# A mixture-of-experts layer whose GpSimd experts are written out, with a second sum for the even experts

## The chip, the cores and the metric

The kernel runs on one core of a Trainium2 chip. The metric is the time of one execution on the device in microseconds (us), the median of several runs. Three runs of the kernel before gave 634.71, 634.94 and 642.0 us, so the median is 634.94 us. The profiled execution took 636.36 us.

## The reference

```python
# x: (4, 512, 512) = 2048 tokens of 512 channels; E = 32 experts, H = 256, K = 4, CAP = 256
r = _L0_cond_ref(x, side, side, w, u, cond)        # forward and backward decayed scans over the tokens
x = x + _L0_ffn_ref(r, gate_w, bias_corr, up_w, down_w, shared_up_w, shared_down_w)

# _L0_ffn_ref, cut:
scores = sigmoid(flat @ gate_w.T)
topk_idx, topk_w = route_tokens(scores, bias_corr)      # 4 experts of 32 for each token
xe = zeros((E, CAP, D)).at[e_flat, pos].set(flat[tok], mode='drop')   # at most 256 tokens an expert
h = relu2(einsum('ecd,ehd->ech', xe, up_w))
ye = einsum('ech,edh->ecd', h, down_w)
routed = sum over the 4 experts of a token of weight * ye
shared = relu2(hidden @ shared_up_w.T) @ shared_down_w.T
return routed + shared
```

A token's result is therefore a sum of its own row, the shared expert and four routed experts. A token occurs at most once in one expert's list, but may occur in the lists of any two experts.

## The kernel before, in words

All of it is float32, with each matmul done as three passes over a high and a low part. The program is written engine by engine, with semaphores by hand; no scheduler moves anything.

**First part (0 to about 315 us).** Four batches of 512 tokens run through the scans on VectorE, the router and the shared expert. Each finished row, with its 32 routing weights behind it, goes to `token_rows` in HBM (2176 bytes a row); x plus the shared expert goes to `out`. `out` has 256 spare rows behind the 2048 (slots of an expert's list that hold no token point there). Line 321 zeroes these spare rows by one transfer of 512 KB out of `hq` ("h_square"); the first `Square` of the shared expert, which overwrites `hq`, waits for that store on ScalarE (lines 622 to 624).

**Second part (about 315 us to the end).** 32 experts, each in this order:

- SyncE loads the expert's two weight matrices (512 KB each), four experts ahead.
- GpSimd copies the expert's two columns of row numbers out of `t_gather` into `gather_index` (line 1176), waits for the copy, and issues two indirect gathers of 128 rows each (line 1189). Gathers are numbered by expert, g(e) below. g(e) also waits until g(e-2) has landed, since the two share an index buffer, and until TensorE has transposed the rows of e-4, whose place it takes.
- TensorE in step e transposes the rows of expert e+1 (line 466), computes the up product of e, then the down product of e-1. ScalarE and VectorE split everything in high and low parts.
- ScalarE scales the result by the routing weight into `y` (line 719), which has room for two experts.
- GpSimd copies two columns of `t_scatter` into `scatter_index`, and issues two indirect DMAs of 128 rows that add `y` into `out` (line 1200), a(e) below. Since two experts may add to the same row, a(e) is issued only when a(e-1) has landed (line 1195). Nothing but the addresses differs between these DMAs; each is 256 KB in rows of 2048 bytes.

GpSimd's order of issue is g(e+3), then a(e-1), for each e (`step`, line 1215). It is written as a loop of four experts a turn with the first and last experts outside it (`turns`, line 254).

Of the kernel before, what the change touches and what calls it, by code (L numbers as in the profile page):

```python
# [6 lines left out]
FP = mybir.dt.float32  # L7
FR = mybir.dt.float32r
F16 = mybir.dt.float16
I32 = mybir.dt.int32  # L10
# [5 lines left out]
B, T, C = 4, 512, 512  # L16
NTOK = B * T
# [4 lines left out]
CAP = 256  # L22
SCALE = 2.5
P = 128
# [9 lines left out]
KLIM = 30.0  # L34
EXP_KLIM = 10686474581524.463
RAW = 4


def adaln_moe_kernel(nc, xT, kT, xrow, cond, wdec, ubon, gateT, bias, upT, downT, supT, sdownT, out):
    rows = nc.dram_tensor("token_rows", [NTOK, ROW], FP, kind="Internal").ap()  # L40

    ctx = ExitStack()
    with ctx:
        def sb(name, shape, dt=FP):
            return ctx.enter_context(nc.sbuf_tensor(name, shape, dt))

        def sem(name):
            return ctx.enter_context(nc.semaphore(name))
# [95 lines left out]
        blkbig = nb.rearrange("p (g b e) -> p g b e", g=NG, e=EL)  # L144
        dblk = db[:, 2 * NS * E:2 * NS * E + NG * SB].rearrange("p (g b) -> p g b", g=NG)
        lsel = oa[:, 0, :, :].rearrange("p g (a b) -> p g a b", a=8)
        gi = sb("gather_index", [P, 2, NS], I32)
        si = sb("scatter_index", [P, 2, NS], I32)
        wx = sb("slot_weight", [P, RAW, NS])


# [35 lines left out]
        s_esq, s_ehh, s_ehl = sem("s_e_square"), sem("s_e_hi"), sem("s_e_lo")  # L187
        s_yd, s_y = sem("s_y_done"), sem("s_y_scaled")
        s_sc = [sem("s_scattered0"), sem("s_scattered1")]
        s_ix = sem("s_index_copied")  # L190

        s_go = sem("s_indirect_may_go")

        NT = B * NC
        EARLY = len(acc)
# [58 lines left out]
        def turns(eng, step):  # L254

            for e in range(-1, PER):
                step(e, e // PER, e % PER)
            with eng.Fori(1, E // PER - 1) as i:
                for u in range(PER):
                    step(i * PER + u, i, u)  # L260
            for e in range(E - PER, E + 1):
                step(e, e // PER, e % PER)

        def has(e, d):

            return not isinstance(e, int) or 0 <= e + d < E
# [5 lines left out]
        def _(sp):  # L272
# [37 lines left out]
            for s in range(B + 1):  # L310
                for c in range(NC):
                    n = NC * s + c + 3
                    if n < NT:
                        load_tile(n)
                    if s >= 2 and c == 1:
                        results_of(s - 2)
                    for q in LOAD_AT.get(n - 3, ()):
                        load_stage(q)
                if s == 0:
                    sp.wait_ge(s_zero, 1)  # L320
                    sp.dma_start(out[NTOK:NTOK + CAP, :].rearrange("(h p) c -> p h c", h=NS),
                                 hq[:, :, :]).then_inc(s_zst, 16)
                if s >= 1:
                    rows_of_x(s - 1)
                    if s == B:
                        results_of(s - 1)
                if s == B - 1:
                    sp.wait_ge(s_flat, NT)
                    for x in (0, 1):
                        sp.wait_ge(s_rowd[x], 16 * NI * B // 2)  # L330
                    for e in range(RAW):
                        sp.dma_start(raw[:, e, 0:UPW], upT[e]).then_inc(s_raw[e], 16)
                        sp.dma_start(raw[:, e, UPW:UPW + DNW], downT[e]).then_inc(s_raw[e], 16)


            with sp.Fori(1, E // RAW) as i:
                for u in range(RAW):
                    sp.wait_ge(s_upl, i * RAW + (u - RAW + 1))
                    sp.dma_start(raw[:, u, 0:UPW], upT[bass.ds(i * RAW + u, 1)].rearrange("o p n -> (o p) n")).then_inc(s_raw[u], 16)
                    sp.wait_ge(s_dnl, i * RAW + (u - RAW + 1))  # L340
                    sp.dma_start(raw[:, u, UPW:UPW + DNW], downT[bass.ds(i * RAW + u, 1)].rearrange("o p n -> (o p) n")).then_inc(s_raw[u], 16)


        @block.tensor
# [201 lines left out]
        def _(act):  # L546
# [61 lines left out]
            def post(J):  # L608
# [11 lines left out]
                    act.wait_ge(s_free, m + 1)  # L620
                wait(act, s_hl, J - 1)
                if J == 0:
                    act.wait_ge(s_zst, 16)
                act.activation(hq[:, J % 2, :], relu, ACT.Square).then_inc(s_sq, 1)
                act.wait_ge(s_sq, J + 1)
                if J >= 3:
# [497 lines left out]
        def _(pl):  # L1124
# [42 lines left out]
                                 pattern=[[P // NS, NS], [8, 8]], channel_multiplier=-1))  # L1167
            seq(pl.tensor_tensor(low[:, :], low8[:, 0, :], low8[:, 1, :], ALU.add))
            pl.sem_inc(s_cst, 1)
            base = n[0]  # L1170
            pl.memset(hq[:, :, :], 0.0).then_inc(s_zero, 1)
            for b in range(B):
                store_weights(b)

            def copy_index(dst, src, at, count):
                pl.tensor_copy(dst, src[:, bass.ds(at, NS)]).then_inc(s_ix, 1)  # L1176
                pl.wait_ge(s_ix, count)

            def gather(e, i, u, count):

                if not (isinstance(e, int) and e < RAW):
                    pl.wait_ge(s_tr, 2 * (e - RAW) + 2)
                    pl.wait_ge(s_wx, e - RAW + 1)
                if not (isinstance(e, int) and e < 2):
                    pl.wait_ge(s_xg[(u - 2) % RAW], (i + (u - 2) // RAW + 1) * 32)
                copy_index(gi[:, u % 2, :], tgat, e * NS, count)
                pl.sem_inc(s_go, 1)
                for h in range(NS):
                    pl.indirect_dma_start(xe[:, u, h, :], None, rows[:, :],  # L1189
                                          bass.IndirectOffsetOnAxis(ap=gi[:, u % 2, h:h + 1], axis=0)).then_inc(s_xg[u], 16)  # L1190

            def add_result(e, i, u, count):

                if not (isinstance(e, int) and e < 1):
                    pl.wait_ge(s_sc[(u - 1) % 2], (2 * (i + (u - 1) // PER) + ((u - 1) % PER) // 2 + 1) * 32)
                copy_index(si[:, u % 2, :], tscat, e * NS, count)
                for h in range(NS):
                    pl.wait_ge(s_y, 2 * e + h + 1)
                    pl.sem_inc(s_go, 1)
                    pl.indirect_dma_start(out[:, :], bass.IndirectOffsetOnAxis(ap=si[:, u % 2, h:h + 1], axis=0),  # L1200
                                          yb[:, 2 * (u % 2) + h, :], None, compute_op=ALU.add).then_inc(s_sc[u % 2], 16)

            pl.wait_ge(s_tab, 1)
            pl.wait_ge(s_flo, NT)
# [1 line left out]
            for x in (0, 1):  # L1206
                pl.wait_ge(s_rowd[x], 16 * NI * B // 2)
            for e in range(RAW - 1):
                gather(e, 0, e, base + e + 1)
            for i in range(NI):  # L1210
                pl.wait_ge(s_out[i], 16 * B)
            pl.wait_ge(s_zst, 16)


            def step(e, i, u):
                if isinstance(e, int):
                    done = base + RAW - 1 + max(0, min(e, E - 3)) + max(0, e - 1)
                else:
                    done = e * 2 + (base + 2)
                if has(e, 3) and not (isinstance(e, int) and e < 0):  # L1220
                    gather(e + 3, i + (u + 3) // PER, (u + 3) % PER, done + 1)
                    done = done + 1
                if has(e, -1):
                    add_result(e - 1, i + (u - 1) // PER, (u - 1) % PER, done + 1)

            turns(pl, step)
            for x in (0, 1):
                pl.wait_ge(s_sc[x], 32 * E // 2)


# [32 lines left out]
```

## Time and profile before

| | |
|---|---|
| median of three runs | 634.94 us |
| profiled execution, its own time | 636.36 us |
| its span, first to last instruction | 634.6 us |
| TensorE busy | 461.1 us (73%) |
| VectorE busy | 418.4 us (66%) |
| ScalarE busy | 348.3 us (55%) |
| GpSimd busy | 209.0 us (33%) |
| mean granted TensorE clock | 0.890 |
| moved by DMA | 94.79 MB, 149 GB/s over the span |

The span is the profiled execution from its first to its last instruction; the execution's own time is 1.8 us more. The 16 DMA engines' busy share is given as one mean number: at 1.00 every engine has a packet in hand all the time (a little over 1.00 is possible, as packets overlap). "Landing" is the time from the issue of a DMA to its completion on its semaphore.

### The profile page before, as it was taken

How to read it: one execution, taken by the hardware profiler on the slowest of the kernel's cores; microseconds unless marked ns; L12 is line 12 of the kernel's file. 1: busy time of each engine (PE TensorE's matmuls, PEld its weight loads, DVE VectorE, ACT ScalarE, POOL GpSimd, SP SyncE). 2: the span in 40 equal slices, each digit the busy share in tenths (PEclk: the TensorE clock that was granted, in tenths of full speed). 3: DMA queues.
4: the chain of work that ended last, by engine and by line, in shares of the span. 5: the costliest groups of instructions: out<-in, count | busy, mean ns of one | idle time of the engine just before them, and what ended most of it. 6: DMA issues, size and time to landing. Idle time of an engine off the chain costs nothing.

```text
span 634.6 us, 8023 instructions
## 1 busy us (share of the span) xinstructions
PE 461.1 (73%) x2428; PEld 384.2 (61%) x2428; DVE 418.4 (66%) x763; ACT 348.3 (55%) x520; POOL 209.0 (33%) x223
## 2 busy tenths in 40 slices
PE   0035938877798779899998667877876779669940
PEld 0023725655685557678887666766775768659830
DVE  6999699996999798955387354454644654554600
ACT  5655727735674746344377466464844665566620
POOL 3000000000000000000445476667656766676542
PEclk9997988968799889999999789788977899889975
DMA  8312112322123300074489888899989889987654
GB/s 266 106 63 73 60 54 94 122 98 85 38 99 123 110 5 1 34 279 157 106 292 235 222 189 232 192 246 246 206 209 251 198 219 235 246 205 159 92 65 61
DMA packets 37370, 94.79 MB, mean 149 GB/s; under 512 B 5024, under 2 KB 5152, under 8 KB 37344
## 3 DMA queue, kind: packets, MB, share of 16 engines
q0 software_dynamic: 14464, 34.87, 29.4%
q1 hardware_dynamic: 20288, 55.33, 25.0%
q10 hardware_dynamic: 2592, 4.28, 1.9%
q8 instruction: 12, 0.20, 0.1%
q14 instruction: 14, 0.11, 0.1%
HBM read 68.51 MB, written 25.95 MB: 149 GB/s over the span
## 4 chain that ended last, share of the span: by engine, by line
DVE 28%; DMA 23%; PE 22%; issue 13%; POOL 6%; ACT 5%; SPq 1%; POOLq 1%; DVEq 0%; ACTq 0%
DMA out_rows<-y,scatter_index 15%; PE bank L348 7%; PE bank L349 6%; PE bank L350 6%; DMA flat_or_gathered<-token_rows,gather_index 6%; DVE work L836 5%; DVE work L839 4%; POOL out_rows L1200 4%; DVE work L788 3%; PE bank L466 2%; DVE h_lo L881 2%; DVE work L852 2%; DVE work L843 2%; DMA work<-kT 1%; DVE parts L876 1%
## 5 line engine op out<-in xcount | busy, mean ns | idle before, releaser
L1200 POOL DMA_INDIRECT out_rows<-y,scatter_index x64 | 108.9, 1702 | 39.1 <-ACT y L719 14.8
L1127 POOL DMA_DIRECT2D token_rows<-r_weight x4 | 3.3, 824 | 275.8 <-DVE r_weight L993 275.8
L466 PE MATMUL bank<-ident,flat_or_gathered 128*128 128x128 f32 x256 | 42.7, 321 | 58.3 <-DMA flat_or_gathered<-token_rows,gather_index 57.8
L1189 POOL DMA_INDIRECT flat_or_gathered<-token_rows,gather_index x64 | 68.9, 1076 | 37.0 <-POOL gather_index L1176 26.8
L466 PEld LDWEIGHTS bank<-ident,flat_or_gathered 128*128 128x128 f32 x256 | 35.0, 165 | 67.9 <-issue 63.9
L1080 DVE TENSOR_TENSOR parts<-work,parts 128x1024 fp32r<-128x1024 f32 x32 | 39.4, 1230 | 55.0 <-ACT parts L680 55.0
L348 PE MATMUL bank<-shared_down,h_hi 128*128 128x512 f32 x128 | 53.8, 420 | 23.1 <-DVE h_lo L881 23.1
L719 ACT ACTIVATE y<-bank,slot_weight 128x512 f32<-128x512 f32 x64 | 43.7, 688 | 36.1 <-PE bank L350 19.1
L348 PE MATMUL bank<-parts,shared_up 128*128 128x512 f32 x128 | 55.4, 432 | 10.0 <-ACT h_relu L619 7.5
L349 PE MATMUL bank<-parts,shared_up 128*128 128x512 f32 x128 | 53.6, 419 | 0.0
L350 PE MATMUL bank<-parts,shared_up 128*128 128x512 f32 x128 | 53.4, 417 | 0.0
L348 PE MATMUL bank<-parts,h_hi 128*128 128x512 f32 x128 | 50.8, 397 | 2.5 <-ACT y L719 2.5
L349 PE MATMUL bank<-shared_down,h_hi 128*128 128x512 f32 x128 | 52.3, 408 | 0.0
L350 PE MATMUL bank<-shared_down,h_lo 128*128 128x512 f32 x128 | 52.1, 407 | 0.0
L349 PE MATMUL bank<-parts,h_hi 128*128 128x512 f32 x128 | 50.9, 397 | 0.0
L350 PE MATMUL bank<-parts,h_lo 128*128 128x512 f32 x128 | 50.5, 395 | 0.0
L1092 DVE CAST h_hi<-h_square 128x512 fp32r<-128x512 f32 x32 | 14.8, 464 | 52.9 <-PE bank L350 49.8
L701 ACT ACTIVATE h_relu<-bank 128x512 f32<-128x512 f32 x32 | 19.1, 598 | 53.1 <-PE bank L350 53.1
L348 PE MATMUL bank<-parts,gate_hi 128*32 128x512 f32 x16 | 8.0, 500 | 53.0 <-DVE parts L876 53.0
L348 PEld LDWEIGHTS bank<-shared_down,h_hi 128*128 128x128 f32 x128 | 25.5, 200 | 31.3 <-DVE h_lo L881 26.0
L348 PE MATMUL bank<-shared_up,parts 128*128 128x256 f32 x128 | 41.9, 327 | 0.0
L1085 DVE TENSOR_TENSOR parts<-work,parts 128x1024 fp32r<-128x1024 f32 x32 | 39.0, 1220 | 2.0 <-ACT parts L685 2.0
(174 smaller groups left out, 1328.7 us busy)
## 6 DMA issues: line engine op xcount, KB each, us to landing
work<-upT SPq DMA_DIRECT2D x32, 512.0 KB, 6.5
work<-downT SPq DMA_DIRECT2D x32, 512.0 KB, 5.6
work<-kT SPq DMA_DIRECT2D x16, 256.0 KB, 3.1
work<-xT SPq DMA_DIRECT2D x16, 256.0 KB, 3.8
token_rows<-rows_out ACTq DMA_DIRECT2D x16, 256.0 KB, 2.0
y<-xrow SPq DMA_DIRECT2D x16, 256.0 KB, 4.7
out_rows<-y SPq DMA_DIRECT2D x16, 256.0 KB, 3.5
y<-sdownT SPq DMA_DIRECT2D x4, 512.0 KB, 5.2
```

Source lines behind the costliest of these rows:

```text
L348: pe.matmul(dst, lhs[0], rhs[0], start=first, stop=False)
L349: pe.matmul(dst, lhs[0], rhs[1], start=False, stop=False)
L350: return pe.matmul(dst, lhs[1], rhs[0], start=False, stop=last)
L466: ins = pe.transpose(tbank[n][:, o:o + P], xe[:, u, h, c * P:(c + 1) * P], ident[:, :])
L701: act.activation(hr[:, :], ring[u % 2][:, :], ACT.Relu).then_inc(s_free, 1)
L719: act.activation(yb[:, 2 * (u % 2) + h, :], ybank[h][:, :], ACT.Copy, scale=wx[:, u, h:h + 1]).then_inc(s_y, 1)
L836: return dve.tensor_tensor_scan(dst, decay(n), src, 0.0, ALU.mult, ALU.add)
L839: return link(dve.tensor_tensor_scan(x[:, ::-1], decay(n), x[:, ::-1], 0.0, ALU.mult, ALU.add))
L1080: dve.tensor_tensor(parts[u % 2][:, 1, 0:UPW], raw[:, u, 0:UPW], parts[u % 2][:, 0, 0:UPW].bitcast(FP), ALU.subtract).then_inc(s_upl, 1)
L1085: dve.tensor_tensor(parts[u % 2][:, 1, UPW:UPW + DNW], raw[:, u, UPW:UPW + DNW], parts[u % 2][:, 0, UPW:UPW + DNW].bitcast(FP), ALU.subtra ...
L1189: pl.indirect_dma_start(xe[:, u, h, :], None, rows[:, :], bass.IndirectOffsetOnAxis(ap=gi[:, u % 2, h:h + 1], axis=0)).then_inc(s_xg[u], 16)
L1200: pl.indirect_dma_start(out[:, :], bass.IndirectOffsetOnAxis(ap=si[:, u % 2, h:h + 1], axis=0), yb[:, 2 * (u % 2) + h, :], None, compute_o ...
```

## The change

GpSimd's experts are written out one by one, without the loop. The index copies are gone: the DMAs read their row numbers straight from `t_gather` and `t_scatter`, and so g(e) no longer waits for g(e-2). A new HBM tensor `half_sum` takes the results of the even experts 0 to 28; the odd ones and expert 30 go to `out`. a(e) waits for a(e-2), the last one on the same tensor; a(30) waits for a(29), and a(31) for a(30). `half_sum` (2304 rows) is zeroed by nine more stores of 512 KB on SyncE's queue behind the one that was there, and ScalarE's wait before it overwrites `hq` now counts all ten. At the end SyncE, once a(28) has landed, loads the 2048 rows of `half_sum` into `shared_down` in two DMAs of 2 MB, and GpSimd, once all results have landed, adds them into `out` by two accumulating DMAs of 2 MB in pieces of 8192 bytes.

```diff
 def adaln_moe_kernel(nc, xT, kT, xrow, cond, wdec, ubon, gateT, bias, upT, downT, supT, sdownT, out):
     rows = nc.dram_tensor("token_rows", [NTOK, ROW], FP, kind="Internal").ap()
+    half_sum = nc.dram_tensor("half_sum", [NTOK + CAP, C], FP, kind="Internal").ap()
...
+                    for q in range(NZ):
+                        sp.dma_start(half_sum[q * CAP:(q + 1) * CAP, :].rearrange("(h p) c -> p h c", h=NS),
+                                     hq[:, :, :]).then_inc(s_zst, 16)
...
+            sp.wait_ge(s_sc[0], 32 * (E // 2 - 1))
+            for x in (0, 1):
+                sp.dma_start(sdn[x][:, :, :].bitcast(FP),
+                             half_sum[x * NJ * P:(x + 1) * NJ * P, :].rearrange("(p j) c -> p j c", p=P)).then_inc(s_half, 16)
...
-                    act.wait_ge(s_zst, 16)
+                    act.wait_ge(s_zst, 16 * (1 + NZ))
...
-            def copy_index(dst, src, at, count):
-                pl.tensor_copy(dst, src[:, bass.ds(at, NS)]).then_inc(s_ix, 1)
-                pl.wait_ge(s_ix, count)
-
-            def gather(e, i, u, count):
-
-                if not (isinstance(e, int) and e < RAW):
+            def gather(e):
+
+                i, u = divmod(e, RAW)
+                if e >= RAW:
                     pl.wait_ge(s_tr, 2 * (e - RAW) + 2)
                     pl.wait_ge(s_wx, e - RAW + 1)
-                if not (isinstance(e, int) and e < 2):
-                    pl.wait_ge(s_xg[(u - 2) % RAW], (i + (u - 2) // RAW + 1) * 32)
-                copy_index(gi[:, u % 2, :], tgat, e * NS, count)
                 pl.sem_inc(s_go, 1)
                 for h in range(NS):
                     pl.indirect_dma_start(xe[:, u, h, :], None, rows[:, :],
-                                          bass.IndirectOffsetOnAxis(ap=gi[:, u % 2, h:h + 1], axis=0)).then_inc(s_xg[u], 16)
-
-            def add_result(e, i, u, count):
-
-                if not (isinstance(e, int) and e < 1):
-                    pl.wait_ge(s_sc[(u - 1) % 2], (2 * (i + (u - 1) // PER) + ((u - 1) % PER) // 2 + 1) * 32)
-                copy_index(si[:, u % 2, :], tscat, e * NS, count)
+                                          bass.IndirectOffsetOnAxis(ap=tgat[:, e * NS + h:e * NS + h + 1], axis=0)).then_inc(s_xg[u], 16)
+
+            def add_result(e):
+
+                x = e % 2
+                if e >= E - 2:
+                    pl.wait_ge(s_sc[1 - x], 32 * ((e + 1) // 2))
+                elif e >= 2:
+                    pl.wait_ge(s_sc[x], 32 * (e // 2))
+                dst = half_sum if x == 0 and e < E - 2 else out
                 for h in range(NS):
                     pl.wait_ge(s_y, 2 * e + h + 1)
                     pl.sem_inc(s_go, 1)
-                    pl.indirect_dma_start(out[:, :], bass.IndirectOffsetOnAxis(ap=si[:, u % 2, h:h + 1], axis=0),
-                                          yb[:, 2 * (u % 2) + h, :], None, compute_op=ALU.add).then_inc(s_sc[u % 2], 16)
+                    pl.indirect_dma_start(dst[:, :], bass.IndirectOffsetOnAxis(ap=tscat[:, e * NS + h:e * NS + h + 1], axis=0),
+                                          yb[:, 2 * x + h, :], None, compute_op=ALU.add).then_inc(s_sc[x], 16)
...
+            for e in range(E):
+                if e + RAW - 1 < E:
+                    gather(e + RAW - 1)
+                add_result(e)
             for x in (0, 1):
                 pl.wait_ge(s_sc[x], 32 * E // 2)
+            pl.wait_ge(s_half, 32)
+            for x in (0, 1):
+                pl.dma_start(out[x * NJ * P:(x + 1) * NJ * P, :].rearrange("(p j) c -> p j c", p=P),
+                             sdn[x][:, :, :].bitcast(FP), accum_op=ALU.add,
+                             max_dma_last_dim=8192).then_inc(s_whole, 16)
+            pl.wait_ge(s_whole, 32)
```

GpSimd's order before, from gather g(3) to a(1), the fourth gather and those behind it (`flat_or_gathered` holds the gathered rows):

```order
L1176 COPY gather_index<-t_gather 128x2
L1189 DMA flat_or_gathered<-token_rows,gather_index 128x544 x2
L1176 COPY gather_index<-t_gather 128x2
L1189 DMA flat_or_gathered<-token_rows,gather_index 128x544 x2
L1176 COPY scatter_index<-t_scatter 128x2
L1200 DMA out_rows<-y,scatter_index 2304x512 x2
L1176 COPY gather_index<-t_gather 128x2
L1189 DMA flat_or_gathered<-token_rows,gather_index 128x544 x2
L1176 COPY scatter_index<-t_scatter 128x2
L1200 DMA out_rows<-y,scatter_index 2304x512 x2
```

The same place after, from g(0) on (the first row holds g(0) to g(3)):

```order
L1191 DMA flat_or_gathered<-token_rows,t_gather 128x544 x8
L1205 DMA half_sum<-y,t_scatter 2304x512 x2
L1191 DMA flat_or_gathered<-token_rows,t_gather 128x544 x2
L1205 DMA out_rows<-y,t_scatter 2304x512 x2
L1191 DMA flat_or_gathered<-token_rows,t_gather 128x544 x2
L1205 DMA half_sum<-y,t_scatter 2304x512 x2
```

The copies are gone, results alternate between the two tensors, and g(e+3), which stood ahead of a(e-1), stands behind it: before the order was g(4), a(0), g(5), a(1), and now it is a(0), g(4), a(1), g(5).

SyncE's order after, where `hq` is stored (tile 6 of 16 of the scans; the row of nine is new):

```order
L278 DMA work<-kT 128x512
L281 DMA work<-xT 128x512
L322 DMA out_rows<-h_square 128x2x512
L325 DMA half_sum<-h_square 128x2x512 x9
L278 DMA work<-kT 128x512
L281 DMA work<-xT 128x512
L287 DMA y<-sdownT 128x1024
```

The loads of tile 7 and of one chunk of `sdownT` now stand behind nine more stores in SyncE's queue.

## Rows read from the trace of the kernel before

**Rows 1.** The page, section 1: busy time, share of the span, count.
```profile
PE 461.1 (73%) x2428; PEld 384.2 (61%) x2428; DVE 418.4 (66%) x763; ACT 348.3 (55%) x520; POOL 209.0 (33%) x223
```

**Rows 2.** Busy time by stretch: stretch, length, engines, granted clock, DMA share, GB/s.
```profile
345.00:585.00 240.00, 185.45 (x1102) 167.70 (x1101) 121.76 (x175) 137.35 (x198) 157.29 (x152) 0.87 0.89 217
591.00:634.60 43.60, 17.45 (x95) 14.47 (x93) 7.57 (x11) 10.87 (x16) 17.83 (x14) 0.73 0.50 67
```

**Rows 3.** The DMA view, 336 to 585 us: issues, count, us to landing.
```profile
flat_or_gathered<-token_rows,gather_index POOLq DMA_INDIRECT x52, 6.0
out_rows<-y,scatter_index POOLq DMA_INDIRECT x52, 5.4
```

**Rows 4.** Groups of GpSimd's instructions by line: the index copies, busy, mean ns, idle before.
```profile
L1176 POOL COPY gather_index<-t_gather 128x2 int32 (+1 forms) x32 | 28.8, 900 | 23.9 <-DVE t_scatter L1048 14.5 <-DMA out_rows<-y 9.4
L1176 POOL COPY scatter_index<-t_scatter 128x2 int32 (+1 forms) x32 | 8.5, 265 | 39.8 <-DMA out_rows<-y,scatter_index 39.7
```

**Rows 5.** The chain that ended last, 412 to 437 us: start, us, what.
```profile
414.74 6.65 DMA out_rows<-y,scatter_index
...
428.66 8.03 DMA flat_or_gathered<-token_rows,gather_index
```

**Rows 6.** Timeline of GpSimd: start, us, instruction, idle before it.
```profile
343.83 1.62 POOL L1200 DMA_INDIRECT out_rows<-y,scatter_index  x1 [0.86 <-ACT y L719]
...
440.49 1.62 POOL L1200 DMA_INDIRECT out_rows<-y,scatter_index  x1 [0.92 <-POOL scatter_index L1176]
442.42 1.58 POOL L1200 DMA_INDIRECT out_rows<-y,scatter_index  x1 [0.30 <-issue]
443.44 0.82 POOL L1176 COPY gather_index<-t_gather 128x2 int32 x1
445.10 1.03 POOL L1189 DMA_INDIRECT flat_or_gathered<-token_rows,gather_index  x1 [0.84 <-POOL gather_index L1176]
446.43 0.98 POOL L1189 DMA_INDIRECT flat_or_gathered<-token_rows,gather_index  x1 [0.30 <-issue]
...
591.23 1.71 POOL L1200 DMA_INDIRECT out_rows<-y,scatter_index  x1 [0.86 <-ACT y L719]
```

**Rows 7.** Timeline of GpSimd, the last two experts.
```profile
615.84 1.56 POOL L1200 DMA_INDIRECT out_rows<-y,scatter_index  x1 [0.82 <-ACT y L719]
...
622.65 0.18 POOL L1176 COPY scatter_index<-t_scatter 128x2 int32<-128x2 int32 x1 [3.39 <-DMA out_rows<-y,scatter_index]
```

**Rows 8.** Timeline of TensorE and ScalarE: starts of TensorE's steps, and a result.
```profile
436.92 1.51 PE L466 MATMUL bank<-ident,flat_or_gathered 128*128 128x128 f32 x8 [4.00 <-DMA flat_or_gathered<-token_rows,gather_index]
444.98 1.03 PE L466 MATMUL bank<-ident,flat_or_gathered 128*128 128x128 f32 x8
451.48 1.03 PE L466 MATMUL bank<-ident,flat_or_gathered 128*128 128x128 f32 x8
...
450.39 0.69 ACT L719 ACTIVATE y<-bank,slot_weight 128x512 f32<-128x512 f32 x1 [0.20 <-PE bank L350]
```

**Rows 9.** Busy time by stretch, as in group 2: inside one scatter, one expert's pair, plain loads.
```profile
626.50:627.50 1.00, 0.00 (x0) 0.00 (x0) 0.00 (x0) 0.00 (x0) 0.58 (x1) 0.50 1.05 182
618.00:622.00 4.00, 0.00 (x0) 0.00 (x0) 0.00 (x0) 0.00 (x0) 1.26 (x1) 0.50 0.96 124
12.00:14.00 2.00, 0.00 (x0) 0.00 (x0) 1.25 (x4) 1.40 (x2) 0.00 (x0) 1.00 1.02 414
```

**Rows 10.** The zero store: stretch, landing (DMA view), issue, and ScalarE behind it.
```profile
52.00:54.00 2.00, 1.50 (x7) 0.89 (x5) 2.00 (x4) 1.96 (x3) 0.00 (x0) 1.00 0.86 297
...
out_rows<-h_square SPq DMA_DIRECT2D x1, 512.0 KB, 4.3
...
50.66 0.43 SPq L321 DMA_DIRECT2D out_rows<-h_square  x1
...
70.47 0.62 ACT L624 ACTIVATE h_square<-onehot_a 128x512 f32<-128x512 f32 x1
...
72.79 1.04 ACT L606 ACTIVATE shared_down<-y 128x1024 fp32r<-128x1024 f32 x1
```

More of the change, by code:

```diff
@@ L36 @@
 RAW = 4
+NZ = (NTOK + CAP) // CAP
 def adaln_moe_kernel(nc, xT, kT, xrow, cond, wdec, ubon, gateT, bias, upT, downT, supT, sdownT, out):
     rows = nc.dram_tensor("token_rows", [NTOK, ROW], FP, kind="Internal").ap()
+    half_sum = nc.dram_tensor("half_sum", [NTOK + CAP, C], FP, kind="Internal").ap()
     ctx = ExitStack()
@@ L146, in adaln_moe_kernel @@
         lsel = oa[:, 0, :, :].rearrange("p g (a b) -> p g a b", a=8)
-        gi = sb("gather_index", [P, 2, NS], I32)
-        si = sb("scatter_index", [P, 2, NS], I32)
         wx = sb("slot_weight", [P, RAW, NS])
@@ L189, in adaln_moe_kernel @@
         s_sc = [sem("s_scattered0"), sem("s_scattered1")]
-        s_ix = sem("s_index_copied")
+        s_ix = sem("s_constant_made")
         s_go = sem("s_indirect_may_go")
+        s_half, s_whole = sem("s_half_sum_loaded"), sem("s_half_sum_added")
         NT = B * NC
@@ L1169, in _ @@
             pl.sem_inc(s_cst, 1)
-            base = n[0]
             pl.memset(hq[:, :, :], 0.0).then_inc(s_zero, 1)
@@ L1208, in _ @@
             for e in range(RAW - 1):
-                gather(e, 0, e, base + e + 1)
+                gather(e)
             for i in range(NI):
                 pl.wait_ge(s_out[i], 16 * B)
[L1212 to L1226, printed above, removed]
+            pl.wait_ge(s_zst, 16 * (1 + NZ))
+            for e in range(E):
+                if e + RAW - 1 < E:
+                    gather(e + RAW - 1)
+                add_result(e)
             for x in (0, 1):
                 pl.wait_ge(s_sc[x], 32 * E // 2)
+            pl.wait_ge(s_half, 32)
[4 more added lines that the diff above has]
+            pl.wait_ge(s_whole, 32)
 def kernel(**inputs):
```

## The prediction

> **What bounds the kernel now.** I read the busy line first: no engine is full over the span, TensorE has 73% [rows 1]. The change touches the experts' part, so I read that part alone. Between 345 and 585 us TensorE is busy 185 of 240 us and GpSimd 157, but the 16 DMA engines have a share of 0.89 [rows 2]. The pace comes from GpSimd's timeline: the first scatter of expert 1 is issued at 343.83 and that of expert 27 at 591.23 [rows 6], 247.4 us for 26 experts, 9.52 us each. One expert therefore keeps the DMA engines busy for 0.89 x 9.52 = 8.47 us. TensorE's step, from one block of transposes to the next, takes 6.50 us at its best (444.98 to 451.48) and 8.06 us when it starts after a wait (436.92 to 444.98) [rows 8].
>
> The chain of waits shows what alternates as the limit: a landing of a scatter (6.65 us), for which GpSimd holds back the next one, and behind that a gather that is issued late and takes 8.03 us to land, with TensorE waiting for it [rows 5]. So the pace is set by GpSimd's serial order of issue and landing, with a DMA system behind it that has 11% left. The change takes away the first; the second remains.
>
> **What the change removes.** The 64 index copies, 28.8 and 8.5 us in all, and a wait of about 0.84 to 0.92 us behind each [rows 4, 6]: about 2.9 us of GpSimd's time an expert, (28.8+8.5)/32 + 0.84 + 0.92. The wait for a(e-1) goes too. A scatter then starts as soon as its `y` is written. What is late next is the gather, because it now stands behind that scatter. I follow it through two TensorE steps. In the step that began at 444.98, `y` of the first half was started at 450.39 and written at 451.08 [rows 8], 6.1 us into the step. The first scatter of the pair is issued 0.1 us later; the second follows 1.93 us behind it (440.49, 442.42), 1.6 us later, when that scatter's issue of 1.58 us is over, the first gather can start (a copy of 0.82 and a wait of 0.84 stand there now), and 1.33 us after that the second (445.10, 446.43) [rows 6]. It lands after 6.0 us [rows 3], and TensorE starts 0.2 us later: 6.1 + 0.1 + 1.93 + 1.6 + 1.33 + 6.0 + 0.2 = 17.3 us. These rows belong to expert e+3, and TensorE wants them two steps on. Two steps thus take at least 17.3 us, 8.6 us an expert; with the slow step of 8.06 us in place of 6.50, 18.8 us, 9.4 an expert. The bound by DMA is 8.47. I take 9.05 us, near the middle of the gather's two bounds: the DMA share would be 0.94, and TensorE waits in nearly every step, so both step lengths will occur. Gain: 26 x (9.52 - 9.05) = 12.2 us. Between the first two experts 12.9 us pass now (3.4 over the pace, mostly a scatter that lands late); I take off 2. GpSimd's own work in the new loop is about 1.33 + 1.3 + 1.93 + 1.9 = 6.5 us an expert and stays below the pace. Writing the loop out changes nothing else that a row shows: cost nothing.
>
> **What it adds at the end.** The merge moves 4.19 MB through accumulating DMAs, and nothing covers it: it waits for a(31). For its rate there are these rows. A pair of scatters (0.52 MB, pieces of 2048 bytes) runs at 124 GB/s as a whole, but inside one, past the start of it, at 182 GB/s with the engines full, while plain loads run at 414 [rows 9]. Half of 414, as the destination has to be read as well, would be 207. The merge is two large DMAs of pieces four times as long, so the start of each counts little, and I take the middle of 182 and 207, 195 GB/s: 21.5 us. What a pair costs beside its data: 6.81 us from the first issue to the landing of both (615.84 to 622.65) [rows 7], less 0.52 MB / 124 = 4.2, is 2.6 us. Together **24.1 us**. Ends: 22.9 us at 207 GB/s, and 36.4 at 124 GB/s; below that only the plain rate, 12.7 us, which is a rival.
>
> The load of `half_sum` (4.19 MB, 10.1 us at 414 GB/s) starts when a(28) has landed, with a(29), a(30) and a(31) still to be done one behind the other. The stretch from 591 us has a DMA share of 0.50 [rows 2], so there is room for it. It slows a(29) and a(30) by some 2 us each. Against that, each of the last waits loses its copy and the 0.8 us behind it, and a(28) and a(29) overlap. I set the tail at nothing; bounds -4 to +4 us.
>
> **What it adds at the start.** Ten stores of 0.52 MB instead of one are issued from 50.66 on, and ScalarE first overwrites `hq` at 70.47 [rows 10]. The one store ran at 297 GB/s with a share of 0.86, 345 at full share [rows 10]. 5.24 MB at 345 is 15.2 us, at 297 17.7 us: with 1.5 us ahead of the first byte they are done at 67.4 to 69.9 us, just ahead of 70.47. Behind them stand tile 7 (which the code takes later than the next) and the chunk of `sdownT` that ScalarE takes at 72.79 [rows 10], 1.05 MB more, 3.0 to 3.5 us: 70.4 to 73.4. Cost nothing; its bounds are 0 and 4 us. If this cover is gone, each us is lost in full, since VectorE waits for that `Square` by way of ScalarE.
>
> **Sum.** 636.4 (the profiled execution's own time) - 12.2 - 2 + 24.1 = **646 us**, 1.8% over the median of 634.94. The profiled execution is 1.4 us above that median, which I leave in.
>
> **The rivals.**
>
> *The second sum gives nothing (660 us).* The pace stays at 9.5 us, because a gather that is issued behind its scatter also drains behind it. For it: gathers already take up to 8 us to land [rows 5], and the same sum with 8.0 in place of 6.0 and the slow step gives 20.8 us for two experts, over the 19.0 of now. It decides where the mean landing of gathers rises over 6.2 us with slow steps, or over 7.8 with fast ones. Against it: 6.0 is today's median with the engines at 0.89. Then 636.4 + 24.1 = 660.5. The Trainium skill ("DMA: Bandwidth & Descriptors", SWDGE vs HWDGE vs iDMA) says that only one queue is allocated for GpSimd's DMAs; by that rule gathers and scatters share one line, and the time would be this rival's. No row here separates the two. Chance 0.17.
>
> *The DMA engines fill up (630 us).* The pace drops to the 8.47 us of DMA work, and the first pair loses all its 3.4 us: 636.4 - 27.3 - 3.4 + 24.1 = 629.8. For it: shares above 1.00 occur [rows 9]; against it, the gather's two-step bound of 8.6. Chance 0.15.
>
> *The merge is as fast as a plain copy (635 us).* 12.7 us in place of 24.1, so 634.9. Against it: 182 GB/s at a full share inside a scatter [rows 9]. The same page (Anatomy of one DMA) fits a GpSimd DMA as about 2.0 us plus its bytes at 436 GB/s; that would be an estimate of 11.6 us for the merge and a time of 634. The row inside a scatter speaks against it, at less than half that rate. Chance 0.08.
>
> *The merge runs like a pair of scatters (659 us).* If the cost goes with bytes at the whole pair's 124 GB/s: 36.4 us, 658.6. Chance 0.12.
>
> *The zero stores hold ScalarE (669 us).* If each store needs its whole landing of 4.3 us [rows 10], ten end at 94 us, 23 us late. It decides from an end past 70.47. Chance 0.03, as the loads between 12 and 14 us, on the same queue, overlap at a full share [rows 9].
>
> **How the numbers follow.** My forecast, 646 with 639 to 653 around it (pace 8.8 to 9.3), has a chance of 0.45. Within 2%, which is what a measurement of this kernel can tell from no change, is 622 to 647.6. Two thirds of the forecast lie there, most of the second and third rival, and a little of the others: 0.50. Slower by over 2%: the rest of the forecast and the first, fourth and fifth rival, 0.45. Faster by over 2% needs the full pace and the plain rate together (618): 0.05. The range that leaves 2 in 10 out is 631 to 661.
>
> **What would show it.** Right: first scatters of experts 1 and 27 some 235 us apart; TensorE's transposes waiting for gathers in most steps; DMA share 0.92 to 0.96 there; from the merge's first issue to the end about 24 us plus what follows the last landing now; the tenth zero store landed before 70.5 us. Wrong: scatters more than 245 or less than 225 us apart (the two pace rivals), a merge under 16 or over 32 us, or ScalarE's `Square` later than 72 us.

## The result: 9.5% slower, and the profile after

The changed kernel took 697.27 us, the median of 4 runs (695.34 to 700.16), beside 635.5 us for the kernel before (the median of four runs, 634.71 to 642.0: one more than the three ahead of the prediction). The ratio of the two is 1.095, with a 95% interval of 1.087 to 1.103. The forecast of 646 us and its range of 631 to 661 missed it. The profiled execution took 695.34 us with a span of 693.6 us, 59.0 us more than before.

The busy line of the page, and two stretches (stretch, length, engines, granted clock, DMA share, GB/s): the experts' loop and the merge.

```profile
PE 464.6 (67%) x2428; PEld 389.3 (56%) x2428; DVE 419.3 (60%) x763; ACT 349.5 (50%) x520; POOL 198.8 (29%) x161
```

```profile
345.00:600.00 255.00, 178.21 (x1041) 161.56 (x1040) 116.34 (x165) 132.85 (x190) 140.98 (x96) 0.83 0.77 199
672.00:688.00 16.00, 0.00 (x0) 0.00 (x0) 0.00 (x0) 0.00 (x0) 0.00 (x0) 0.50 1.03 214
```

Every engine does the same work in more time. In the loop the DMA share is 0.77 where it was 0.89 [rows 2], and the DMA engines move 199 GB/s in place of 217. GpSimd's timeline tells where the 59.0 us lie (start, us, instruction, idle before it):

```profile
336.58 1.62 POOL L1205 DMA_INDIRECT out_rows<-y,t_scatter  x1 [0.84 <-ACT y L728]
...
616.78 1.62 POOL L1205 DMA_INDIRECT out_rows<-y,t_scatter  x1 [0.31 <-ACT y L728]
...
634.24 1.55 POOL L1205 DMA_INDIRECT out_rows<-y,t_scatter  x1 [2.37 <-issue]
...
651.09 1.55 POOL L1205 DMA_INDIRECT out_rows<-y,t_scatter  x1 [12.73 <-ACT y L728]
...
659.05 1.55 POOL L1205 DMA_INDIRECT out_rows<-y,t_scatter  x1 [4.56 <-DMA out_rows<-y,t_scatter]
...
666.41 2.56 POOL L1228 DMA_DIRECT2D out_rows<-shared_down  x2 [3.95 <-issue]
```

These are the first scatters of experts 1, 27, 29, 30 and 31, and the merge.

| piece | before | after | difference | forecast |
|---|---|---|---|---|
| up to the first scatter of expert 0 | 330.9 | 329.1 | -1.9 | 0 |
| expert 0 to expert 1 | 12.9 | 7.5 | -5.4 | -2 |
| expert 1 to expert 27 (26 experts) | 247.4 | 280.2 | **+32.8** | **-12.2** |
| expert 27 to expert 31 | 32.4 | 42.3 | +9.9 | 0 |
| expert 31 to the end of the span | 11.0 | 34.6 | +23.6 | +24.1 |

The merge came out as forecast. The start came out 1.9 us early, and the first pair gained 3.4 us more than forecast. The pace missed: 10.78 us an expert (280.2 / 26) in place of 9.52, where 9.05 was forecast.

One round of two experts in the loop shows how. First GpSimd:

```profile
436.09 1.61 POOL L1205 DMA_INDIRECT half_sum<-y,t_scatter  x1 [6.92 <-issue]
438.01 2.23 POOL L1205 DMA_INDIRECT half_sum<-y,t_scatter  x1 [0.30 <-issue]
440.54 1.01 POOL L1191 DMA_INDIRECT flat_or_gathered<-token_rows,t_gather  x1 [0.30 <-issue]
441.86 0.98 POOL L1191 DMA_INDIRECT flat_or_gathered<-token_rows,t_gather  x1 [0.30 <-issue]
...
458.65 1.61 POOL L1205 DMA_INDIRECT half_sum<-y,t_scatter  x1 [9.30 <-issue]
```

Then the starts of TensorE's steps:

```profile
449.05 1.94 PE L475 MATMUL bank<-ident,flat_or_gathered 128*128 128x128 f32 x8 [6.69 <-DMA flat_or_gathered<-token_rows,t_gather]
458.33 1.03 PE L475 MATMUL bank<-ident,flat_or_gathered 128*128 128x128 f32 x8
```

The scatter of an even expert goes out at 436.09. Behind its second half stands the gather, issued at 440.54 and 441.86. TensorE, idle for 6.69 us, starts at 449.05 when that gather lands, and the result of this step lets the scatter of 458.65 go. That is the round which the prediction followed, through 18.8 us with its slow step; here it takes 22.56 us, and 21.6 on average (280.2 / 13). The two sides take turns for a good part of it: TensorE stands still between 444 and 446 us while the DMA engines are at a share of 1.04, then starts at a granted clock of 0.50 (1.2 GHz), and between 456 and 460 us nothing is under way on the DMA engines:

```profile
444.00:446.00 2.00, 0.00 (x0) 0.00 (x0) 1.94 (x2) 0.98 (x2) 1.70 (x2) 0.73 1.04 390
...
450.00:452.00 2.00, 2.00 (x11) 2.00 (x10) 1.04 (x2) 1.19 (x2) 0.00 (x0) 0.50 1.01 304
...
456.00:458.00 2.00, 2.00 (x10) 1.63 (x9) 0.81 (x2) 1.70 (x3) 0.00 (x0) 1.00 0.00 0
458.00:460.00 2.00, 2.00 (x18) 1.88 (x17) 0.31 (x1) 1.47 (x2) 1.35 (x1) 1.00 0.00 0
```

TensorE's wait for gathers in the view of waits (us in total, times, longest), first the kernel before in 345 to 585 us, then the changed kernel in 340 to 620 us:

```profile
PE bank L466 <- DMA flat_or_gathered<-token_rows,gather_index: 56.3, 16, 6.1
...
PE bank L475 <- DMA flat_or_gathered<-token_rows,t_gather: 86.0, 16, 7.6
```

That is 2.2 us an expert before (240 us at 9.52) and 3.3 after (280 us at 10.78).

### The profile page after: what moved, and what is told of

Its sections match the earlier page's. It is cut to its first block and busy times, and to the rows that moved or that the text cites. A ratio compares the mean times of both kernels' runs of the same rounds, so it can differ in the third digit from the quotient of the medians.

```text
span 693.6 us, 7750 instructions
## 1 busy us (share of the span) xinstructions
PE 464.6 (67%) x2428; PEld 389.3 (56%) x2428; DVE 419.3 (60%) x763; ACT 349.5 (50%) x520; POOL 198.8 (29%) x161
## 5 line engine op out<-in xcount | busy, mean ns | idle before, releaser
L475 PE MATMUL bank<-ident,flat_or_gathered 128*128 128x128 f32 x256 | 46.2, 340 | 87.2 <-DMA flat_or_gathered<-token_rows,t_gather 86.8
L475 PEld LDWEIGHTS bank<-ident,flat_or_gathered 128*128 128x128 f32 x256 | 38.5, 177 | 96.1 <-issue 83.4
L1205 POOL DMA_INDIRECT half_sum<-y,t_scatter x30 | 57.5, 1917 | 111.2 <-issue 97.3
L1191 POOL DMA_INDIRECT flat_or_gathered<-token_rows,t_gather x64 | 66.2, 1035 | 46.7 <-issue 18.9
L1205 POOL DMA_INDIRECT out_rows<-y,t_scatter x34 | 63.1, 1856 | 30.8 <-ACT y L728 16.6
L1089 DVE TENSOR_TENSOR parts<-work,parts 128x1024 fp32r<-128x1024 f32 x32 | 39.2, 1224 | 52.5 <-ACT parts L689 52.5
L701 ACT ACTIVATE xt<-bank 128x512 fp32r<-128x512 f32 x32 | 18.9, 596 | 70.9 <-PE bank L475 70.9
L357 PE MATMUL bank<-shared_up,parts 128*128 128x256 f32 x128 | 46.0, 360 | 0.0
```

The lines of the kernel that those rows point to most:

```text
L357: pe.matmul(dst, lhs[0], rhs[0], start=first, stop=False)
L475: ins = pe.transpose(tbank[n][:, o:o + P], xe[:, u, h, c * P:(c + 1) * P], ident[:, :])
L701: act.activation(xt[u % 2][0][:, 2 * n:2 * n + 2, :].rearrange("p c s -> p (c s)"), tbank[n][:, :], ACT.Copy).then_inc(s_thi, 1)
L1089: dve.tensor_tensor(parts[u % 2][:, 1, 0:UPW], raw[:, u, 0:UPW], parts[u % 2][:, 0, 0:UPW].bitcast(FP), ALU.subtract).then_inc(s_upl, 1)
L1191: pl.indirect_dma_start(xe[:, u, h, :], None, rows[:, :], bass.IndirectOffsetOnAxis(ap=tgat[:, e * NS + h:e * NS + h + 1], axis=0)).then_i ...
L1205: pl.indirect_dma_start(dst[:, :], bass.IndirectOffsetOnAxis(ap=tscat[:, e * NS + h:e * NS + h + 1], axis=0), yb[:, 2 * x + h, :], None, c ...
```

## The experiments

Three theories stood for the pace. A: the order, with the gather behind the scatter. B: the traffic of two scatters in flight. C: the row numbers read straight from the tables, or the written-out code. "Spacing" below is the time between the first scatters of experts 1 and 27, 247.4 us before and 280.2 after.

**The old order, all else as changed.**

```diff
-            for e in range(E):
+            for e in range(E + 1):
                 if e + RAW - 1 < E:
                     gather(e + RAW - 1)
-                add_result(e)
+                if e >= 1:
+                    add_result(e - 1)
```

> The changed kernel with one thing undone: GpSimd issues g(e+3) ahead of a(e-1) again, as before the change. Theory A (the order): in the changed kernel the gather stands behind the scatter of the step before it, so that every two experts form a closed round of result, scatter, gather, landing and TensorE's step, 21.5 us long. Undone, the first scatters of experts 1 and 27 should be 230 to 245 us apart instead of 280, and the time 645 to 660 us. Theory B (the traffic): the two scatters now in flight together crowd out the gathers, and the order does not matter: still 270 to 285 us apart and 690 to 700 us. Theory C (row numbers read straight from the tables, written-out code): as B.

Spacing 189.3 us, 604.1 us in all, beside 631.4 for the kernel before. The stretch 341 to 530 us and TensorE's wait for gathers in 345 to 530 us:

```profile
341.00:530.00 189.00, 170.39 (x1110) 151.88 (x1109) 120.92 (x177) 137.73 (x202) 152.54 (x104) 0.97 1.03 282
```

```profile
PE bank L475 <- DMA flat_or_gathered<-token_rows,t_gather: 17.9, 13, 6.3
```

Theory A holds in its direction, and B and C fall as causes that work whatever the order: two lines of order are worth 93 us. But the gain was expected to be 35 to 50 us. I had kept the DMA bound of 8.47 us an expert; the pace here is 7.28, and the engines move 282 GB/s. The gathers do not land sooner. In the DMA view (median us from issue to landing) they take 6.6 us in the changed kernel (345 to 600 us) and 7.1 us here (345 to 530 us):

```profile
flat_or_gathered<-token_rows,t_gather POOLq DMA_INDIRECT x48, 6.6
...
flat_or_gathered<-token_rows,t_gather POOLq DMA_INDIRECT x52, 7.1
```

What the old order changes is how much of a landing TensorE has to wait for.

**One sum, new order.** (`dst` is always `out`, a(e) waits for a(e-1), and zero stores, load and merge go.)

> The changed kernel without the second sum: every a(e) goes to the output and waits for a(e-1), no zero stores for a second sum, no load and no merge at the end; the new order and the direct row numbers stay. Theory A: the closed round of two experts stays, and the chain of scatters comes on top of it: 275 to 300 us between the first scatters of experts 1 and 27, 660 to 685 us in all (697 less 23 for the merge and 10 for the load in the tail, plus 0 to 20). Theory B: pace as before or better, 235 to 250 us, 620 to 636 us in all. Theory C: 275 us and over, as A.

Spacing 268.9 us, 653.5 us. Still far over the 247.4 of before, so B falls again. Both are a little over 6 us under A's lower ends: the single chain costs nothing on top, and with the second sum the new order is slower by 11 us of spacing.

**One sum, old order.** (Both edits above.)

> As the run before it, but with the old order too: what is left of the change is the written-out code and the row numbers read straight from the tables, without index copies and the gather's wait for the gather two before. Theory A: 225 to 245 us between the first scatters of experts 1 and 27 (247 before), 615 to 634 us. Theory B: the same. Theory C: 275 us and over, 660 us and over.

Spacing 239.7 us, 623.7 us: 7.7 us less than the kernel before in both. That is one run of each, and runs of the kernel before lie further apart than that (634.71 to 642.0), so the gain of the missing copies is not clear of noise. C is out.

**Copies back, one sum, new order.** The kernel before, with the order alone changed (and written out):

```diff
+                if e >= 2:
+                    pl.wait_ge(s_xg[(u - 2) % RAW], (i + (u - 2) // RAW + 1) * 32)
+                copy_index(gi[:, u % 2, :], tgat, e * NS)
...
+                copy_index(si[:, x, :], tscat, e * NS)
```

> The kernel before, written out (index copies and the gather's wait for the gather two before are there, one sum), with the new order alone: a(e-1) ahead of g(e+3). Theory A: slower than the kernel before by 30 us or more, 665 us and over, since the copies and their waits lengthen the round too. Theories B and C: as the kernel before, 630 to 640 us.

Spacing 273.9 us, 663.0 us beside 631.4. The order alone costs 32 us in the kernel before, as A has it, though the time is 2 us under the 665 that A gave.

**The gather one expert earlier still**, g(e+3) ahead of a(e-2) (`range(E + 2)`, `add_result(e - 2)`):

> The changed kernel with g(e+3) ahead of a(e-2), one expert earlier still than in the kernel before. Theory A (the order; with the old order the same kernel took 604 us, 183.9 us between the first scatters of experts 1 and 27, 7.07 each, at a DMA share of 1.00): the DMA engines are full there, so a gather issued earlier still brings nothing: 178 to 186 us, 598 to 606 us. Rival D: the gather is still late at 7.07, and TensorE's step of 6.5 us is the next limit: 170 to 176 us, 590 to 597 us.

The text on record carries a slip: the old order's spacing is 189.3 us, 7.28 an expert. Here it is 183.5 us, 7.06 an expert, and 595.2 us. The spacing lies in A's band, the time in D's: the step from expert 0 to expert 1 is 5.1 us shorter than in the old order, which neither theory had. What A names as the reason, full DMA engines, is put in doubt by the half-weights experiment below.

**One sum, g(e+3) ahead of a(e-3).**

> One sum, no copies, g(e+3) ahead of a(e-3). With one sum and g(e+3) ahead of a(e-1) it was 239.7 us between the first scatters of experts 1 and 27 and 623.7 us in all. If the chain of scatters, each waiting for the landing of the last (issue 1.93 and a landing of 5.5 to 6.5 us), is what is left as the limit, then 200 to 225 us and 590 to 608 us. If the gathers in one queue with the scatters were the limit whatever the order, 235 to 245 us.

Spacing 253.7 us, 646.8 us: a miss on both sides, slower than with g(e+3) ahead of a(e-1). The waits for 340 to 560 us, and one landing in the chain that ended last (start, us, what), with one in the chain of the run with g(e+3) ahead of a(e-1) below it:

```profile
ACT y L723 <- DMA out_rows<-y,t_scatter: 104.8, 22, 7.8
POOL out_rows L1198 <- ACT y L723: 69.0, 22, 8.3
```

```profile
448.86 7.02 DMA out_rows<-y,t_scatter
...
454.21 6.48 DMA out_rows<-y,t_scatter
```

The chain of scatters is the limit, as the first theory had it, but its landing was sized too low. The second half issued at 448.86 lands after 7.02 us, the next scatter follows 0.85 us later (456.73), and its second half 1.93 us behind that: 9.8 us an expert. ScalarE gets a free `y` only with the same landing, and TensorE stops behind ScalarE. The gathers are issued without a wait (0.30 us of idle time before each), so this order does not hold them up. Why a scatter lands later here than with g(e+3) ahead of a(e-1) is not shown.

**The last step left out** (no load of `half_sum`, no merge):

> The changed kernel as it is, but the last step left out: half_sum is neither loaded nor added into the output (so the even experts' results are missing there). It measures the load's share in the tail. Theory A: the merge itself is 23 us, and the load of half_sum, issued as a(29) goes out, holds a(29) for 14 us instead of 6 and with it a(30): 8 to 10 us more, so 662 to 667 us in all, with a(29) landed 5 to 8 us after its issue. Rival: the tail is 10 us longer for another reason (the late gather of expert 31): 672 to 675 us.

666.2 us, in A's band, spacing 282.7. The first scatters of experts 29 and 30:

```profile
637.47 1.57 POOL L1201 DMA_INDIRECT out_rows<-y,t_scatter  x1 [2.33 <-issue]
...
645.75 1.55 POOL L1201 DMA_INDIRECT out_rows<-y,t_scatter  x1 [4.16 <-ACT y L724]
```

They are 8.3 us apart; in the changed kernel 16.9 (634.24 to 651.09). The load of 4.19 MB is issued at 635.01, between the two halves of a(29). ScalarE waits 10.00 us for the landing of a(29) before it can write the `y` of expert 31, and GpSimd holds a(30) back for the same landing. The load costs 8.6 us here. That is most of the 9.9 us of the tail.

**Two sums, g(e+3) ahead of a(e-3).**

> As the lag of two, with g(e+3) ahead of a(e-3), which is the order in which the two become ready. Theory A: the DMA engines stay the limit, 178 to 186 us between the first scatters of experts 1 and 27, 598 to 606 us. Rival D: 168 to 176 us, 588 to 597 us.

Spacing 185.2 us, 599.1 us, in A's bands. No better than a(e-2).

**The gather between the two halves of the scatter.**

```diff
-            for e in range(E):
-                if e + RAW - 1 < E:
-                    gather(e + RAW - 1)
-                add_result(e)
+            gather(RAW - 1)
+            for e in range(E):
+                add_result(e)          # issues gather(e + RAW) between its two halves
```

> The changed kernel, with each gather moved by half an expert only: g(e+4) is issued between the two halves of a(e) instead of behind both. It shortens the round of two experts by one known piece, the issue of the second half (2.5 us), and lets the gather drain ahead of that half's rows (up to 2 us more). Theory A (a closed round of two experts, 21.5 us in the changed kernel): 17.0 to 19.0 us a round, so 221 to 247 us between the first scatters of experts 1 and 27 instead of 280, and 640 to 664 us in all. Rival (the traffic of two scatters in flight, or anything that does not go through this round): 265 us and over, 680 us and over.

Spacing 271.2 us, 682.0 us: both in the rival's bands, far from A's. One round, GpSimd and then TensorE:

```profile
432.61 1.56 POOL L1205 DMA_INDIRECT half_sum<-y,t_scatter  x1 [7.37 <-ACT y L728]
434.48 1.72 POOL L1191 DMA_INDIRECT flat_or_gathered<-token_rows,t_gather  x1 [0.30 <-issue]
436.50 0.98 POOL L1191 DMA_INDIRECT flat_or_gathered<-token_rows,t_gather  x1 [0.30 <-issue]
```

```profile
445.20 1.94 PE L475 MATMUL bank<-ident,flat_or_gathered 128*128 128x128 f32 x8 [6.34 <-DMA flat_or_gathered<-token_rows,t_gather]
```

The second gather is issued 3.9 us behind the first scatter, where it was 5.8, and TensorE starts 8.7 us after it, where it was 7.2. Of 1.9 us gained in the issue, 1.5 came back in the landing, and the mean round is 20.9 us in place of 21.6. So the round is there (TensorE still waits 6.34 us for its gather), but it is no sum of fixed pieces: in this kernel a landing grew when its issue moved ahead. That the gather waits behind other transfers would explain it, and a part of the rival, the traffic, with it; this run doesn't tell which transfers.

**Half the bytes of the weights, new and old order.**

```diff
-                    sp.dma_start(raw[:, u, 0:UPW], upT[bass.ds(i * RAW + u, 1)].rearrange("o p n -> (o p) n")).then_inc(s_raw[u], 16)
+                    sp.dma_start(raw[:, u, 0:UPW // 2], upT[bass.ds(i * RAW + u, 1)].rearrange("o p n -> (o p) n")[:, 0:UPW // 2]).then_inc(s_raw[u], 16)
```

(and the same for `downT`)

> The changed kernel, with only half of the columns of each expert's two weight matrices loaded from expert 4 on (the rest keeps what an earlier expert left there, so part of the computation is left out); all instructions and all waits stay. 0.52 MB less for each expert. If the round of two experts contains the drain of a burst, it gets shorter by 1.05 MB at 285 to 400 GB/s, 2.6 to 3.7 us: 232 to 247 us between the first scatters of experts 1 and 27 instead of 280, 645 to 665 us in all. If it is a chain of fixed latencies: 272 us and over, 687 us and over.

> The same half loads under the old order (189.3 us between the first scatters of experts 1 and 27, DMA share 1.03, 604 us). If bytes set the pace there, 0.52 MB at 285 to 400 GB/s is 1.3 to 1.8 us an expert, until TensorE's step of 6.5 us stops it (26 x 6.5 = 169): 168 to 176 us, 580 to 592 us. If not: 185 us and over.

New order: spacing 265.6 us, 683.3 us, between the two theories' bands. A quarter of an expert's bytes is worth 1.1 us of a round of 21.6. Old order: spacing 182.4 us, 594.4 us, in spacing between the two again, in time 2 us over the first. The loops of the two, new order first:

```profile
345.00:600.00 255.00, 190.82 (x1122) 173.94 (x1122) 122.33 (x175) 140.54 (x202) 145.05 (x99) 0.84 0.72 154
```

```profile
345.00:520.00 175.00, 164.65 (x1082) 147.85 (x1081) 117.15 (x175) 134.60 (x199) 143.17 (x100) 0.98 0.99 225
```

With a quarter of the bytes gone the DMA share is still 0.99 under the old order, at 225 GB/s. So a share near 1 doesn't show that bytes set the pace. What stands out instead is TensorE, busy 164.65 of 175 us: at 7.0 us an expert it is near its own step of 6.5. That TensorE is the limit there is argued from this row, not shown.

**The merge straight from HBM**, on the kernel with g(e+3) ahead of a(e-2):

```diff
                 pl.dma_start(out[x * NJ * P:(x + 1) * NJ * P, :].rearrange("(p j) c -> p j c", p=P),
-                             sdn[x][:, :, :].bitcast(FP), accum_op=ALU.add,
+                             half_sum[x * NJ * P:(x + 1) * NJ * P, :].rearrange("(p j) c -> p j c", p=P), accum_op=ALU.add,
```

> The kernel with g(e+3) ahead of a(e-2) (595.2 us), and the merge reads half_sum straight from HBM, so that its load through shared_down goes. Theory: the load no longer holds a(29), and with it a(30): 8 to 9 us less, if the merge itself runs as before (23 us): 584 to 588 us. Rival: an accumulating DMA between two places of HBM is slower than from the core's memory (say 150 GB/s in place of 209): 8 us more, no gain, 593 to 597 us.

587.83 us (4 runs), at the upper end of the theory's band; ratio to the kernel before 0.922, interval 0.912 to 0.931. The scatters of experts 29 and 30, and a stretch of the merge:

```profile
534.58 1.55 POOL L1201 DMA_INDIRECT out_rows<-y,t_scatter  x1 [2.38 <-ACT y L724]
...
542.81 1.55 POOL L1201 DMA_INDIRECT out_rows<-y,t_scatter  x1 [4.11 <-ACT y L724]
```

```profile
565.00:569.00 4.00, 0.00 (x0) 0.00 (x0) 0.00 (x0) 0.00 (x0) 0.00 (x0) 0.50 1.01 211
```

They are 8.2 us apart, beside 14.7 (534.76 to 549.48) in the same kernel with the load, timed on the same chip. That confirms that the load costs several us, and the merge runs at 211 GB/s from HBM too.

**The two orders, timed on the same chip.**

> The changed kernel with the old order, as before (604.1 us in one look), now timed: 600 to 608 us, 4 to 6% faster than the kernel before the change.

> The kernel with g(e+3) ahead of a(e-2), as before (595.2 us in one look), now timed on the same chip as the one that merges from HBM: 592 to 598 us.

603.26 us, ratio 0.945 (0.936 to 0.954), and 595.43 us, ratio 0.933 (0.924 to 0.942), both as expected. Beside them and the merge from HBM the kernel before ran six times, from 633.66 to 647.72 us; the slowest run of the three versions took 604.20 us. With such a spread a few us between single runs are no change of the total by themselves. The version that merges from HBM is the best of all: 7.8% under the kernel before, where the changed kernel is 9.5% over it.

| total (spacing), us | one sum | two sums |
|---|---|---|
| g(e+3) ahead of a(e-1) | 623.7 (239.7) | 604.1 (189.3) |
| g(e+3) behind a(e-1) | 653.5 (268.9) | 697.3 (280.2) |

The second sum takes 50 us off the spacing in the old order and adds 11 in the new one. From expert 27 to the end it costs 29 us in the old order (71.9 beside 42.7) and 33 in the new one (76.8 beside 43.4).

## Why the prediction was wrong, by its own steps

**The pace: wrong, and this is the miss.** The step that failed is "I take 9.05 us, near the middle of the gather's two bounds". The mechanism was there (the gather behind its scatter, a round of two experts) and was the right one: undoing that order alone brought the spacing from 280.2 to 189.3 us. Its size was wrong, 18.8 us at the slow end against 22.56 in the round shown. By terms: from TensorE's start to the next scatter 9.6 us (449.05 to 458.65) in place of 7.8; from the scatter to the first gather 4.45 in place of 3.5, as the second half's issue takes 2.23 us and not 1.58; the landing with TensorE's start 7.2 in place of 6.2. The first term holds two misses. The slow step is 9.28 us in place of 8.06: the prediction's was read behind an idle time of 4.00 us [rows 8], here TensorE had stood still for 6.69 us, and its granted clock is 0.50 from 449 to 455 us. And between the `y` (written at 457.85) and its scatter (458.65) lie 0.8 us; the 0.1 us of the sum stands in no row. The forecast also took a value below even its slow sum. Two signs failed with it: a DMA share of 0.94 (it is 0.77), and a TensorE that waits in nearly every step (the long wait stands before every second one).

**The other bound, 8.47 us of DMA work an expert: wrong too**, on the other side. The old order ran at 7.28 us with the same bytes. The share of 0.89 [rows 2] was read as load, with 0.11 to spare; at a share of 1.03 the same transfers moved 282 GB/s in place of 217, and with fewer bytes the share stayed at 0.99. So the share did not measure how much more the engines could move. The Trainium skill ("Perfetto Trace Analysis", Identifying the Most-Contended Engine) calls the occupancy of the 16 DMA engines misleading and looks at HBM utilization instead. The trace agrees on the share, with the numbers above. Nor are the 414 GB/s of plain loads the ceiling of this loop, as a part of its bytes accumulates. An estimate from [rows 9]: an expert's 1.05 MB of weights and 0.56 MB of gathered rows at 414, and 0.52 MB of scatters at 182, make 6.8 us, or some 315 GB/s for the mix. The loop before moved two thirds of that, the old order with two sums nine tenths.

**The tail: mis-sized.** "It slows a(29) and a(30) by some 2 us each": it was 8.6 us for a(29), and a(30) had to wait for it. The share of 0.50 "so there is room for it" did not help: between 638 and 648 us the load fills the engines (a share of 0.98 to 1.09 in each 2 us), and the 0.5 MB of a(29) land only behind that, at 650.3.

**The merge: right.** 23.6 us against 24.1. It ran at 214 GB/s, half of the 414 of plain loads [rows 9], a little over the 195 taken. By the rule of the Trainium skill ("DMA: Bandwidth & Descriptors", Anatomy of one DMA), 2.0 us plus the bytes at 436 GB/s, the estimate was 11.6 us. The trace has double that, and the measurement decides.

**The zero stores: right.** SyncE's issue and ScalarE's two instructions:

```profile
51.04 11.01 SPq L325 DMA_DIRECT2D half_sum<-h_square  x9
...
69.13 0.62 ACT L633 ACTIVATE h_square<-onehot_a 128x512 f32<-128x512 f32 x1
...
72.47 1.06 ACT L615 ACTIVATE shared_down<-y 128x1024 fp32r<-128x1024 f32 x1 [0.92 <-DMA y<-sdownT]
```

The nine stores keep SyncE's queue for 11 us and delay tile 7's loads to 62.10, but the `Square` comes at 69.13 without a wait, no later than the 70.47 of before [rows 10]. The stores ran faster than the 297 to 345 GB/s taken: 396 between 54 and 62 us; the chunk of `sdownT` costs ScalarE 0.92 us that nobody waits for.

**The rivals.** "The second sum gives nothing" had the mechanism that decided, with the condition that "the mean landing of gathers rises over 6.2 us with slow steps"; the median in the loop is 6.6. It stopped at the old pace for no reason: a closed round has no floor at what the kernel did before. The Trainium skill ("DMA: Bandwidth & Descriptors", SWDGE vs HWDGE vs iDMA) has one queue for all of GpSimd's transfers. In the old order the queue is the same and the pace was 7.28, so a shared queue by itself does not hold the pace; whether it lengthens the landing of a gather that stands behind a scatter, no run here settles. The other rivals did not occur, and none of the five reached 697 us.

**What stays open.** The round of two experts holds about 1.1 us that go with the weights' bytes, and 1.5 of 1.9 us of an earlier issue came back in the landing. How the rest divides between transfers queued ahead and fixed latency isn't settled, and the one test that shortened the round by a known piece came out as the rival had it. Nor is why the second sum makes the new order slower (280.2 against 268.9), and what part of the 7.06 us at the best order is TensorE's and what the transfers'.

## What to carry to other kernels

When a rewrite moves a prefetch from ahead of a blocking instruction to behind it, write down the closed round (result, store, prefetch, landing, compute, result) and divide it by the units that are under way in it; its price can exceed everything that the rewrite saves, and its sum must be taken with the terms of a loaded and idle-starting engine, at the slow end. Before adding concurrency to a shared queue, put the fetches that the critical engine needs next ahead of the stores in issue order, and measure how far ahead: here a second expert ahead gained 8 us with two sums, and a third nothing. Read a DMA limit not from the busy share but from GB/s, against what transfers of the same kinds reach in the same trace: accumulating ones reach half of a plain load.

## What the runs showed of the hardware

- Accumulating DMAs into HBM ran at 211 to 214 GB/s in pieces of 8192 bytes, from the core's memory and from HBM alike, half of the 414 GB/s of plain loads; the scatters of 256 KB with their starts reached 124 [rows 9].
- The same loop had a DMA share of 1.03 at 282 GB/s, and of 0.99 at 225 GB/s with half of the weights' bytes left out.
- Gathers issued behind their scatter landed in 6.6 us, and issued ahead of it in 7.1 us, at a pace of 10.8 and 7.3 us an expert: the order, and not a shorter landing, made the difference.
- A load of 4.19 MB from SyncE stretched the gap behind a 0.5 MB scatter on GpSimd's queue from 8.3 to 16.9 us.
- After an idle time of 6.7 us TensorE's granted clock stood at 0.50 (1.2 GHz), and the step then took 9.3 us (449.05 to 458.33) against 6.5 in a step that follows without a gap [rows 8].
